# Seven slots for the first seven tiles of field products, and the write and read-back of the embeddings moved on the sync queue

## The chip, the cores and the metric

The kernel runs on one core of a Trainium2 chip. The metric is the device time of one execution, in microseconds (us). The kernel before takes 1382.77 us, the median of three runs (1382.16 to 1386.38).

## What is computed

The program is the dense part of a recommendation model: 39 table lookups, three layers of a compressed interaction network (CIN), and a small tower. Batch 1024, 39 fields, embeddings of 16 numbers, 128 outputs for each CIN layer, all in float32.

```python
e = jnp.stack([tbl_f[ids[:, f]] for f in range(39)], axis=1)      # 1024 x 39 x 16
def _cin_layer(X0, Xi, W, b):
    Wr = W.reshape(H, F0_, Fi)
    return jnp.einsum('hjk,bjd,bkd->bhd', Wr, X0, Xi) + b[None, :, None]
Xi = X0 = e
for W, b in ((W0, b0), (W1, b1), (W2, b2)):
    Xi = _cin_layer(X0, Xi, W, b)
    res.append(Xi.sum(axis=2))
z = jnp.concatenate(res, axis=1)
h = jnp.concatenate([z, dense_ctx], axis=1)
h = relu(h @ W_top1 + b_top1); h = relu(h @ W_top2 + b_top2); y = h @ W_top3
```

## The kernel before

The batch is worked in eight chunks of 128 samples. A chunk has 16 x 128 = 2048 columns (embedding position by sample). The kernel is hand-scheduled: each engine has its own instruction list, written by a function `step(c, ...)` that is called for c = -1 (the start), 0, 1, ..., 7, and every order between engines is a semaphore wait. `steps` (L267) makes these calls.

**Layer 0** multiplies the 39 fields of X0 with each other. The 20 cyclic shifts of the fields are spread over seven *pair tiles* for each half of the columns: tiles 0 to 5 hold three shifts (117 rows), tile 6 holds two (78 rows); tiles 0 to 6 are the first half of the columns and 7 to 13 the second. For one tile:

- SP copies three stretches of 39 rows of X0 (`x0_both`, shifted by 0, 1, 2, ... rows) into the tile's slot, with one DMA for each shift (`pair_tile`, L316, L327; each 39 x 1024 numbers, 156 KB; all of them are copies within on-chip memory). A tile has so three DMAs, and tile 6 has two.
- VectorE multiplies the slot in place with `x0_rep`, which holds X0 three times, unshifted (`first_product`, L721, L728). In later steps GpSimd does it (L423).
- ScalarE rounds the product to its upper part `pairs_hi` (`pair_upper`, L519, L528), and VectorE (`first_lower`, L731, L738), later GpSimd (L434), subtracts to `pairs_lo`. Both have two slots.
- TensorE multiplies both with the folded weights (`layer0`, L891, L904 to L906), six matmuls of 512 columns for a tile, into the PSUM tensor `l0_ps`.

`x0_rep` holds one half of the columns at a time. For the second half SP copies it again (`rep`, L330, L334), when the products of tiles 0 to 6 are made (semaphore `pair_made`). For chunk 0's first half ScalarE's queue issues it (L606).

**Layer 1** is the main work: for each of 16 column blocks, ten groups (`ring`, four PSUM banks) of three matmuls (L1018 to L1020), whose results ScalarE (L627) and VectorE (L814, L818, L822) scale with a column of `xb` and add up. `xb` holds the chunk's embeddings with samples and positions on the partitions. It is made through DRAM: `x0_write` (L337, L341) writes `e_df` to the scratch tensor `x0_dram` in 2048 runs of 39 numbers, 312 KB, and `xb_back` (L343, L350) reads it in the other layout, when the write has landed (`x0_out`). Both engines wait for the read-back (`xb_in`) ahead of step 0's first group.

In step -1, chunk 0's X0 is gathered (GpSimd, L391; 39 tables for chunk 0, then 39 for chunk 1), moved to `e_df` by ScalarE (`move_x0`, L515, L516, semaphore `e_ready`), transposed by TensorE (L929) and taken out of PSUM to `x0_both` (L556, L747, semaphore `x0t_ready`). Then tiles 0 to 6 are made and multiplied, L504 and L709 take the first half of X1 out of `l0_ps`, and tile 7 is made by VectorE (the last product and lower part of step -1). Step 0 then begins with layer 1, and GpSimd makes tile 8, when its 78 gathers are issued.

For chunk 0's tiles 0 to 6 there are `FIRST_SLOTS` = 4 slots: two in `pairs` and two in `x2_r`, which layer 1 needs only later. `pair_slot` (L183) gives slot `i % 4`, so tiles 4, 5 and 6 take the slots of 0, 1 and 2 again; their copies wait (`pair_lo`) until the lower parts of these are made:

```python
if isinstance(chunk, int) and chunk == 0 and i < PAIR_TILES:
    after(sp, pair_lo, i - FIRST_SLOTS + 1)
    after(sp, v_made, 1)
```

SP's list in step -1 is: wait for `x0t_ready`, tiles 0 to 3, `x0_write`, tile 4, `xb_back`, tiles 5 and 6, `rep` for the second half, tile 7. SP works it strictly in order, so that a wait in it holds back all that follows.

Of the kernel before, what the change touches and what calls it, by code (L numbers as in the profile page):

```python
# [4 lines left out]
FIELDS, D, H = 39, 16, 128  # L5
# [4 lines left out]
def build_tower(nc, dense_ctx, ids, tables, W_top1, b_top1, W_top2, b_top2, W_top3, W0, b0, W1, b1, W2, b2, out):  # L10
# [8 lines left out]
    HALF = COLS // 2  # L19
# [3 lines left out]
    PER_TILE = P // FIELDS  # L23
    PAIR_TILES = -(-SHIFTS // PER_TILE)
    SHIFTS_OF = [min(PER_TILE, SHIFTS - PER_TILE * t) for t in range(PAIR_TILES)]
    ROWS_OF = [n * FIELDS for n in SHIFTS_OF]
    FIRST_SLOTS = 4
    BANK = 512
    GROUP = BANK // H
    GROUPS = -(-FIELDS // GROUP)  # L30
# [90 lines left out]
    with ctx:  # L121
# [31 lines left out]
        pairs = sb("pairs", [PER_TILE * FIELDS, 2, HALF])  # L153
# [8 lines left out]
        g_t = sb("g_t", [P, GCOLS, P])  # L162
# [11 lines left out]
        w2_raw = terms[:, :, :, :, :].rearrange("p s a t b -> p (s a t b)")[:, 0:FIELDS * H]  # L174
        w0_raw = x2_r[:, :, :].rearrange("p g h -> p (g h)")[:, 0:FIELDS * FIELDS]
        more_pairs = x2_r[:, :, :].rearrange("p (s g) h -> p s (g h)", s=2)[0:PER_TILE * FIELDS, :, :]
        v_raw = xb[:, :, :, :].rearrange("p s g f -> p (s g f)")[:, 0:SHIFTS * FIELDS]

        ring = ctx.enter_context(nc.psum_tensor("ring", [P, RING, BANK], f32))
# [3 lines left out]
        def pair_slot(chunk, i):  # L183

            if isinstance(chunk, int) and chunk == 0 and i < PAIR_TILES:
                s = i % FIRST_SLOTS
                count = sum(16 * SHIFTS_OF[k] for k in range(s, i + 1, FIRST_SLOTS))
                return pairs[:, s, :] if s < 2 else more_pairs[:, s - 2, :], pair_in[s], count
            s = i % 2
            return (pairs[:, s, :], pair_in[s],  # L190
                    loads(chunk, s) + SLOT_BEFORE[i] + 16 * SHIFTS_OF[TILE[i][1]])
# [70 lines left out]
        def after(eng, semaphore, count):  # L262

            if not isinstance(count, int) or count > 0:
                eng.wait_ge(semaphore, count)
# [29 lines left out]
        def _(sp):  # L295
# [19 lines left out]
            def step(c, odd, layer1, following, previous, gathers):  # L315
                def pair_tile(chunk, i, slot):  # L316

                    half, t = TILE[i]
                    products, loaded, _ = pair_slot(chunk, i)
                    if isinstance(chunk, int) and chunk == 0 and i < PAIR_TILES:  # L320
                        after(sp, pair_lo, i - FIRST_SLOTS + 1)
                        after(sp, v_made, 1)
                    else:
                        after(sp, pair_lo, TILES * chunk + i - 1)
                    for n in range(SHIFTS_OF[t]):
                        s = PER_TILE * t + n
                        sp.dma_start(products[n * FIELDS:(n + 1) * FIELDS, :],  # L327
                                     x0_t(slot)[s:s + FIELDS, half * HALF:(half + 1) * HALF]).then_inc(loaded, 16)
# [8 lines left out]
                def x0_write():  # L337

                    after(sp, e_ready, c + 2)
                    after(sp, xb_in, 16 * (c + 1))  # L340
                    sp.dma_start(x0_dram, e_df[:, :, 0:FIELDS]).then_inc(x0_out, 16)  # L341
# [17 lines left out]
                if following:  # L359
                    if layer1:  # L360
                        x0_write()
                        rep(c + 1, 0, 1 - odd)
                    else:
                        after(sp, x0t_ready, 4)
                    for i in range(PAIR_TILES):
                        pair_tile(c + 1, i, 1 - odd)
                        if not layer1 and i == FIRST_SLOTS - 1:
                            x0_write()
                        if i == (0 if layer1 else FIRST_SLOTS):
                            xb_back()  # L370
                    rep(c + 1, 1, 1 - odd)
                    pair_tile(c + 1, PAIR_TILES, 1 - odd)
# [730 lines left out]
```

## Time and profile before

| | |
|---|---|
| median of three runs | 1382.77 us |
| the profiled execution | 1382.53 us, of it 1380.7 us from its first to its last instruction |
| mean granted TensorE clock | 0.972 |
| busy: TensorE, VectorE, ScalarE, GpSimd | 92%, 79%, 76%, 65% of the span |

A row of the timeline gives the start of a merged run of instructions (us from the start of the span), its length, the engine, the line, operation, and output and input tensors (buffer digits left out of the names: `x_both` is `x0_both`, `x_r` is `x2_r`, `l_ps` is `l0_ps`), the shapes and the count; in brackets the idle time before it and what ended it. On SP's row the length is that of issuing, not of moving data. A row of the table of stretches gives for each engine (TensorE, its weight loads, VectorE, ScalarE, GpSimd) the busy time and the number of instructions, then the granted TensorE clock (1.00 is full, 0.50 is half), the mean busy share of the 16 DMA engines and the GB/s they moved.

### The profile page before, as it was taken

How to read it: one execution, taken by the hardware profiler on the slowest of the kernel's cores; microseconds unless marked ns; L12 is line 12 of the kernel's file. 1: busy time of each engine (PE TensorE's matmuls, PEld its weight loads, DVE VectorE, ACT ScalarE, POOL GpSimd, SP SyncE). 2: the span in 40 equal slices, each digit the busy share in tenths (PEclk: the TensorE clock that was granted, in tenths of full speed). 3: DMA queues.
4: the chain of work that ended last, by engine and by line, in shares of the span. 5: the costliest groups of instructions: out<-in, count | busy, mean ns of one | idle time of the engine just before them, and what ended most of it. 6: DMA issues, size and time to landing. Idle time of an engine off the chain costs nothing. (4 is left out here: it accounts for less than half of the span.)

```text
span 1380.7 us, 23035 instructions
## 1 busy us (share of the span) xinstructions
PE 1276.3 (92%) x6037; PEld 1038.6 (75%) x6037; DVE 1085.2 (79%) x2680; ACT 1053.7 (76%) x3350; POOL 897.6 (65%) x661
## 2 busy tenths in 40 slices
PE   3168999999999999999998999999999999999998
PEld 2146777788877887788876888788777888778877
DVE  4047888978898778977888778987789778887895
ACT  2137888887888878887887878887888878887784
POOL 6787878766777758766885668777585445454100
PEclk7559999999999999999999999999999999999999
DMA  6162412122222411232121222224122222210000
GB/s 222 35 119 70 84 37 61 48 49 66 47 54 53 79 30 45 67 51 54 47 67 38 48 63 50 51 57 74 30 59 54 47 52 57 52 46 21 1 1 0
DMA packets 68859, 75.58 MB, mean 55 GB/s; under 512 B 47441, under 2 KB 53074, under 8 KB 68594
## 3 DMA queue, kind: packets, MB, share of 16 engines
q1 hardware_dynamic: 58582, 70.97, 22.1%
q0 software_dynamic: 9984, 2.58, 1.8%
q8 instruction: 52, 0.85, 0.3%
q14 instruction: 85, 0.70, 0.2%
q10 hardware_dynamic: 156, 0.48, 0.1%
HBM read 12.64 MB, written 2.56 MB: 11 GB/s over the span
## 5 line engine op out<-in xcount | busy, mean ns | idle before, releaser
L627 ACT ACTIVATE terms<-ring,xb 128x128 f32<-128x128 f32 x2944 | 842.7, 401 | 222.9 <-PE ring L1020 210.8
L822 DVE SCALAR_TENSOR_TENSOR terms<-ring,xb,terms 128x128 f32<-128x128 f32 x1792 | 507.6, 343 | 101.4 <-PE ring L1020 97.8
L1018 PE MATMUL ring<-w_hi,x_hi 128*128 128x512 f32 (+1 forms) x1280 | 557.1, 435 | 18.3 <-DVE terms L822 13.2
L1020 PE MATMUL ring<-w_hi,x_lo 128*128 128x512 f32 (+1 forms) x1280 | 498.4, 389 | 0.0
L1019 PE MATMUL ring<-w_lo,x_hi 128*128 128x512 f32 (+1 forms) x1280 | 497.4, 389 | 0.0
L779 DVE TENSOR_REDUCE x_r<-terms 128x32 f32<-128x800 f32 x512 | 488.6, 975 | 0.5 <-DVE terms L822 0.4
L434 POOL TENSOR_TENSOR pairs_lo<-pairs,pairs_hi 117x1024 fp32r<-117x1024 f32 (+1 forms) x104 | 250.5, 2408 | 284.0 <-ACT pairs_hi L528 283.7
L391 POOL DMA_INDIRECT e_in<-in_tbl,idx x312 | 306.3, 982 | 75.8 <-issue 68.6
L1018 PEld LDWEIGHTS ring<-w_hi,x_hi 128*128 128x128 f32 x1280 | 242.0, 189 | 85.8 <-DVE terms L822 29.1
L1020 PEld LDWEIGHTS ring<-w_hi,x_lo 128*128 128x128 f32 x1280 | 240.8, 188 | 52.0
L1019 PEld LDWEIGHTS ring<-w_lo,x_hi 128*128 128x128 f32 x1280 | 243.0, 190 | 43.3
L423 POOL TENSOR_TENSOR pairs<-x_rep,pairs 117x1024 f32<-117x1024 f32 (+1 forms) x104 | 250.7, 2411 | 12.6 <-DMA pairs<-x_both 8.5
L445 POOL TENSOR_TENSOR blocks<-xb,own 128x312 f32<-128x312 f32 x127 | 91.9, 734 | 59.6 <-PE side L918 58.2
L528 ACT ACTIVATE pairs_hi<-pairs 117x1024 fp32r<-117x1024 f32 (+1 forms) x109 | 118.7, 1089 | 14.2 <-DVE pairs L728 14.2
L814 DVE SCALAR_TENSOR_TENSOR terms<-ring,xb,b_rows 128x128 f32<-128x128 f32 x128 | 44.9, 351 | 101.3 <-PE ring L1020 101.0
L940 PEld LDWEIGHTS side<-g_t,w_t 128*128 128x128 f32 x546 | 102.4, 188 | 20.9
L904 PE MATMUL l_ps<-pairs_hi,v_hi 117*128 117x512 f32 (+1 forms) x224 | 99.7, 445 | 17.5 <-DVE pairs_lo L738 12.9
L940 PE MATMUL side<-g_t,w_t 128*128 128x128 f32 x546 | 104.5, 273 | 0.0
L918 PE MATMUL side<-blocks,x_r 128*128 128x320 f32 x252 | 88.9, 434 | 10.7 <-ACT g_t L534 10.7
L905 PE MATMUL l_ps<-pairs_hi,v_lo 117*128 117x512 f32 (+1 forms) x224 | 90.8, 405 | 0.0
L906 PE MATMUL l_ps<-pairs_lo,v_hi 117*128 117x512 f32 (+1 forms) x224 | 90.5, 404 | 0.0
L904 PEld LDWEIGHTS l_ps<-pairs_hi,v_hi 117*128 117x128 f32 (+1 forms) x224 | 43.6, 195 | 31.4 <-DVE pairs_lo L738 16.5
(102 smaller groups left out, 640.3 us busy)
## 6 DMA issues: line engine op xcount, KB each, us to landing
pairs<-x_both SPq DMA_DIRECT2D x312, 156.0 KB
x_rep<-x_both SPq DMA_DIRECT2D x45, 156.0 KB
e_in<-in_tbl,idx POOLq DMA_INDIRECT x312
terms<-in_L_rec_W SPq DMA_DIRECT2D x1, 2496.0 KB, 10.2
x_scratch<-e_df SPq DMA_DIRECT2D x8, 312.0 KB, 8.6
xb<-x_scratch SPq DMA_DIRECT2D x8, 312.0 KB, 5.0
g_t<-in_L_rec_W SPq DMA_DIRECT2D x4, 512.0 KB, 7.7
x_r<-x_both SPq DMA_DIRECT2D x8, 156.0 KB
```

The lines of the kernel that those rows point to most:

```text
L391: nc.gpsimd.indirect_dma_start(e_in[:, f, slot, :], None, tables[f], bass.IndirectOffsetOnAxis(ap=idx[:, f, slot:slot + 1], axis=0)).then_ ...
L423: nc.gpsimd.tensor_tensor(products[0:rows, :], x0_rep[0:rows, :], products[0:rows, :], ALU.mult).then_inc(pair_made, 1)
L434: nc.gpsimd.tensor_tensor(pairs_lo[0:rows, i % 2, :], pair_slot(chunk, i)[0][0:rows, :], pairs_hi[0:rows, i % 2, :].bitcast(f32), ALU.subt ...
L528: nc.scalar.activation(pairs_hi[0:rows, i % 2, :], pair_slot(chunk, i)[0][0:rows, :], ACT.Copy).then_inc(pair_hi, 1)
L627: last = nc.scalar.activation(term(d, ACT_BEFORE[d][g] + i), twos(ring[:, (GROUPS * d + g) % RING, i * H:(i + 1) * H]), ACT.Copy, scale=sc ...
L779: last = nc.vector.tensor_reduce(twos(x2_r[:, d, h]), terms[:, d % 2, a, 0:TERMS[d], :].rearrange("p a t b -> p a b t"), AX.X, ALU.add)
L822: nc.vector.scalar_tensor_tensor(out=acc, in0=y, scalar=scale_of(j, d, odd), in1=acc, op0=ALU.mult, op1=ALU.add).then_inc(dve_unit, 1)
L904: nc.tensor.matmul(acc, v_hi[0:rows, t, :], p_hi, start=(t == 0), stop=False)
L940: last = nc.tensor.matmul(side[:, 1, 0:P], w2_t[:, j * H:(j + 1) * H], g_t[:, j, :], start=(j == 0), stop=(j == FIELDS - 1))
L1018: nc.tensor.matmul(acc, x1_hi[:, x], w1_hi[:, w], start=True, stop=False)
L1019: nc.tensor.matmul(acc, x1_hi[:, x], w1_lo[:, w], start=False, stop=False)
L1020: nc.tensor.matmul(acc, x1_lo[:, x], w1_hi[:, w], start=False, stop=True).then_inc(y_group, 1)
```

## The change

Seven slots instead of four: `FIRST_SLOTS = PAIR_TILES`. The three new slots, `late_pairs`, lie in `g_t`, whose first content, the raw W1, has been read when the last of the three set-up rounds of TensorE is done (`setup_ps` = 3); its next writer comes in the middle of step 0. So tiles 4, 5 and 6 wait for that semaphore in place of `pair_lo`. The write to DRAM moves from behind tile 3 to ahead of the wait for X0's transposes, and the read-back from behind tile 4 to behind tile 6.

```diff
-    FIRST_SLOTS = 4
+    FIRST_SLOTS = PAIR_TILES
...
+        late_pairs = g_t[:, :, :].rearrange("p j b -> p (j b)")[0:PER_TILE * FIELDS, 0:3 * HALF].rearrange(
+            "p (s x) -> p s x", s=3)
...
-                return pairs[:, s, :] if s < 2 else more_pairs[:, s - 2, :], pair_in[s], count
+                products = pairs[:, s, :] if s < 2 else more_pairs[:, s - 2, :] if s < 4 else late_pairs[:, s - 4, :]
+                return products, pair_in[s], count
...
                     if isinstance(chunk, int) and chunk == 0 and i < PAIR_TILES:
-                        after(sp, pair_lo, i - FIRST_SLOTS + 1)
                         after(sp, v_made, 1)
+                        if i >= 4:
+                            after(sp, setup_ps, len(ROUNDS))
...
                         x0_write()
                         rep(c + 1, 0, 1 - odd)
                     else:
+                        x0_write()
                         after(sp, x0t_ready, 4)
                     for i in range(PAIR_TILES):
                         pair_tile(c + 1, i, 1 - odd)
-                        if not layer1 and i == FIRST_SLOTS - 1:
-                            x0_write()
-                        if i == (0 if layer1 else FIRST_SLOTS):
+                        if i == (0 if layer1 else PAIR_TILES - 1):
                             xb_back()
```

SP's list in step -1, from tile 0 to tile 7 and on, before (the x2_r slots are `x_r`, `x_both` is the source of all copies):

```order
L327 DMA pairs<-x_both 39x1024 x6
L327 DMA x_r<-x_both 39x1024 x6
L341 DMA x_scratch<-e_df 2048x1x39
L327 DMA pairs<-x_both 39x1024 x3
L350 DMA xb<-x_scratch 128x16x39
L327 DMA pairs<-x_both 39x1024 x3
L327 DMA x_r<-x_both 39x1024 x2
L334 DMA x_rep<-x_both 39x1024 x3
L327 DMA pairs<-x_both 39x1024 x20
```

and in the changed kernel:

```order
L345 DMA x_scratch<-e_df 2048x1x39
L331 DMA pairs<-x_both 39x1024 x6
L331 DMA x_r<-x_both 39x1024 x6
L331 DMA g_t<-x_both 39x1024 x8
L354 DMA xb<-x_scratch 128x16x39
L338 DMA x_rep<-x_both 39x1024 x3
L331 DMA pairs<-x_both 39x1024 x20
```

The twenty copies of tiles 0 to 6 now stand in one run, with the write ahead and the read behind them.

VectorE's list in step -1 keeps its order: the product of tile i stands ahead of the lower part of tile i-1. Its piece for tiles 4 to 6 in the changed kernel, with the semaphores waited for:

```order
L731 TENSOR_TENSOR g_t<-x_rep,g_t 117x1024 [waits pair_in4,rep_in]
L741 TENSOR_TENSOR pairs_lo<-x_r,pairs_hi 117x1024 [waits pair_used,pair_hi]
L731 TENSOR_TENSOR g_t<-x_rep,g_t 117x1024 [waits pair_in5,rep_in]
L741 TENSOR_TENSOR pairs_lo<-g_t,pairs_hi 117x1024 [waits pair_used,pair_hi]
L731 TENSOR_TENSOR g_t<-x_rep,g_t 78x1024 [waits pair_in6,rep_in]
```

Only the place of the products (`g_t`) and the load semaphores (`pair_in4` to `pair_in6`) are new.

## Rows read from the trace of the kernel before

**Rows 1.** The page: the busiest engine over the span.
```profile
PE 1276.3 (92%) x6037; PEld 1038.6 (75%) x6037; DVE 1085.2 (79%) x2680; ACT 1053.7 (76%) x3350; POOL 897.6 (65%) x661
```

**Rows 2.** Timeline of VectorE from 73 to 113 us.
```profile
74.89 1.23 DVE L728 TENSOR_TENSOR pairs<-x_rep,pairs 117x1024 f32<-117x1024 f32 x1 [0.24 <-DMA pairs<-x_both]
...
79.14 1.23 DVE L728 TENSOR_TENSOR x_r<-x_rep,x_r 117x1024 f32<-117x1024 f32 x1 [1.89 <-DMA x_r<-x_both]
...
82.30 1.23 DVE L728 TENSOR_TENSOR x_r<-x_rep,x_r 117x1024 f32<-117x1024 f32 x1 [0.80 <-DMA x_r<-x_both]
...
89.69 1.23 DVE L728 TENSOR_TENSOR pairs<-x_rep,pairs 117x1024 f32<-117x1024 f32 x1 [5.03 <-DMA pairs<-x_both]
...
95.15 1.22 DVE L728 TENSOR_TENSOR pairs<-x_rep,pairs 117x1024 f32<-117x1024 f32 x1 [3.10 <-DMA pairs<-x_both]
...
97.43 1.22 DVE L728 TENSOR_TENSOR x_r<-x_rep,x_r 78x1024 f32<-78x1024 f32 x1
...
108.77 1.23 DVE L728 TENSOR_TENSOR pairs<-x_rep,pairs 117x1024 f32<-117x1024 f32 x1 [1.68 <-DMA pairs<-x_both]
...
112.26 0.34 DVE L814 SCALAR_TENSOR_TENSOR terms<-ring,xb,b_rows 128x128 f32<-128x128 f32 x1
```

**Rows 3.** Timeline of SP's queue: the issues from 61 to 122 us.
```profile
61.46 10.48 SPq L327 DMA_DIRECT2D pairs<-x_both  x6
71.98 7.51 SPq L327 DMA_DIRECT2D x_r<-x_both  x6
79.54 0.62 SPq L341 DMA_DIRECT2D x_scratch<-e_df  x1
80.27 3.51 SPq L327 DMA_DIRECT2D pairs<-x_both  x3
88.07 0.39 SPq L350 DMA_DIRECT2D xb<-x_scratch  x1
88.56 2.49 SPq L327 DMA_DIRECT2D pairs<-x_both  x3
...
98.72 2.33 SPq L334 DMA_DIRECT2D x_rep<-x_both  x3
101.09 20.68 SPq L327 DMA_DIRECT2D pairs<-x_both  x12
```

**Rows 4.** Timeline of ScalarE: `e_df`'s last part, step 0's begin, tile 8's upper part.
```profile
55.08 0.70 ACT L516 ACTIVATE e_df<-e_in 128x304 f32<-128x304 f32 x1
...
111.00 4.60 ACT L627 ACTIVATE terms<-ring,xb 128x128 f32<-128x128 f32 x16
115.45 1.07 ACT L528 ACTIVATE pairs_hi<-pairs 117x1024 fp32r<-117x1024 f32 x1
```

**Rows 5.** Timeline of TensorE: layer 1's first matmul and its fifth group.
```profile
107.24 0.47 PE L1018 MATMUL ring<-w_hi,x_hi 128*128 128x512 f32 x1 [2.61 <-DVE x_lo L709]
...
112.18 0.51 PE L1018 MATMUL ring<-w_hi,x_hi 128*128 128x512 f32 x1 [0.37 <-ACT terms L627]
```

**Rows 6.** DMA landing times over the run: the write (L341), then the read-back (L350).
```profile
DMA to landing us min/median/max: 8.4/8.6/8.8
...
DMA to landing us min/median/max: 3.9/5.0/5.4
```

**Rows 7.** Stretches of 1 us: begin of X0's copies, and end of step 0's write.
```profile
62.00:63.00 1.00, 1.00 (x12) 1.00 (x11) 0.00 (x0) 0.00 (x0) 0.69 (x2) 1.00 0.17 25
63.00:64.00 1.00, 0.45 (x5) 0.21 (x2) 0.00 (x0) 0.00 (x0) 0.87 (x1) 1.00 0.85 193
...
156.00:157.00 1.00, 0.70 (x4) 0.26 (x3) 0.49 (x2) 1.00 (x5) 1.00 (x1) 1.00 0.09 7
```

**Rows 8.** Timeline of GpSimd: the end of its gathers and tile 8's product.
```profile
107.47 0.23 POOL L409 COPY idx<-ids_sb 128x39 int32<-128x39 int32 x1
111.95 2.67 POOL L423 TENSOR_TENSOR pairs<-x_rep,pairs 117x1024 f32<-117x1024 f32 x1 [4.25 <-DMA pairs<-x_both]
```

**Rows 9.** Timeline of SP's queue in step 0: the write alone on the queue.
```profile
149.75 0.58 SPq L341 DMA_DIRECT2D x_scratch<-e_df  x1
```

## The prediction

> **What bounds the kernel now.** The first view is the page: TensorE is busy for 92% of the span [rows 1], so outside the start and the end only TensorE's work counts, and the change doesn't touch it there. The edits lie in step -1, between 56 and 110 us, where TensorE is often idle because layer 0's tiles come one by one. What counts is when step 0 begins: whatever brings it forward moves all that follows by the same amount, since the rest is paced by TensorE and by waits between engines, not by a clock on the wall. The second view is therefore the timeline of that stretch, engine by engine.
>
> On VectorE [rows 2] the reader sees seven products (L728) that mostly wait for copies ("<-DMA"). Those of tiles 1, 2 and 3 come at 74.89, 79.14 and 82.30 us. That of tile 4 comes only at 89.69, after 5.03 us of idle time, and that of tile 5 at 95.15, after 3.10 us. The third view, SP's queue [rows 3], says why. Tile 4's three copies were issued at 80.27, but directly behind the write to DRAM (79.54). Tile 5's copies stand behind the read-back, which waits for that write to land: SP issued nothing from 83.78 to 88.07. So the two transfers through DRAM stand in the midst of the tiles, and the last tiles pay.
>
> What follows tile 6's product (97.43) is a chain. SP issues `rep` for the second half when this product is made (98.72, L334), then tile 7; that tile's product starts at 108.77 after a wait for its copies; then ScalarE rounds it and starts step 0's terms at 111.00 [rows 4], VectorE at 112.26 [rows 2]. TensorE starts layer 1 at 107.24 [rows 5], but it can fill only four banks before somebody empties one: its fifth group starts at 112.18, released by ScalarE's terms. So step 0 is paced by the chain product 6, `rep`, tile 7, terms, and layer 1's own start has some slack before it.
>
> **The change, part by part.**
>
> *Seven slots.* This removes three waits for `pair_lo`; it adds no instruction. Alone they cost little (tile 4's copies were issued when the queue was free of tile 3's); they matter together with the second edit, which gives twenty copies in a run. How fast does a run land? From tile 1's product (74.89) to tile 3's (82.30), both released by copies, six copies landed in 7.41 us: 1.235 us each. Issuing keeps the same pace: x_r's six took 7.51 us [rows 3]. So after tile 3 at 82.30: tile 4 at 82.30 + 3 x 1.235 = 86.0, tile 5 at 89.7, tile 6, which has two copies, at 92.2. Before, product 6 started at 97.43. That is **5.2 us** earlier. Bounds: the cadence of tile 1 to 2 is 4.25 / 3 = 1.42 us a copy, that of tile 2 to 3 is 3.16 / 3 = 1.05. With eight copies this puts product 6 at 93.6 or 90.7, a gain of 3.8 or 6.7. I take the mean, as both cadences alternate in the same undisturbed run.
>
> Does VectorE, ScalarE or TensorE hold product 6 instead? A product and a lower part take 1.2 us each, 2.4 a tile, less than the 3.7 between landings. The order product i, lower part i-1 also stays, so TensorE gets the tiles as far behind the products as now.
>
> *The chain behind product 6.* Before, product 6 to tile 7's product took 108.77 - 97.43 = 11.3 us, and layer 1's start came 9.8 us after product 6. Neither piece contains work that the change lengthens, except for the read-back (below). So both move up by 5.2.
>
> *A cap by GpSimd.* Tile 8's product is GpSimd's, and GpSimd is bound by its gathers until 107.47 + 0.23 = 107.7. It started at 111.95 after 4.25 us of idle time [rows 8], and was done at 114.62, while ScalarE wanted it at 115.45 [rows 4], 0.83 us later. So step 0 can move up by 4.25 + 0.83 = 5.1 us before ScalarE meets a product that isn't there. I take **5.1** for 5.2; above it, the gain of 6.7 would be worth about 5.1 too, perhaps a little more where ScalarE has slack.
>
> *The write ahead of the copies.* It is issued when `e_ready` comes, at 55.78 [rows 4], instead of at 79.54. X0's copies are issued at 61.46 as before, on the same queue. Covers: the DMA engines are idle there, 25 GB/s in 62 to 63 us, and the copies' data begin to move at about 63.0 (193 GB/s) [rows 7]. The write's own data: in step 0, where it stands alone, it was issued at 149.75 [rows 9], and by 156 to 157 the traffic was down to 7 GB/s [rows 7], so it was over some 6.3 us after its issue. From 55.8 this gives 62.1: no delay. Its landing time of 8.4 to 8.8 us [rows 6] would give 64.6 at the worst: 1.6 us of delay for all tiles. Bounds 0 and 1.6; I take **0.2**, near the row of the traffic, because the copies need the engines and not the write's acknowledgement.
>
> The Trainium skill speaks against this place of the write. "DMA: Bandwidth & Descriptors", section "Queues, rings and completion order", says that each DMA engine takes a ring's descriptors in order, and that a DMA's semaphore increment is a strongly ordered write, which lands only after all earlier writes of that engine. By this rule the first copies could not be reported before the write to DRAM has landed, at 64.6 us; as the second product needs nine copies, and starts only at 74.89, it would cost nothing there, and the sum would stay. The trace agrees with the rule where it matters: tile 4's copies behind the write, due at 86.0 by their cadence, came at 89.7.
>
> *The read-back behind tile 6.* It is issued some 2.7 us ahead of the last landing, as tile 3's last copy was (79.49 against 82.30), so at about 89.6, and lands 3.9 to 5.4 us later [rows 6]: at 93.5 to 95.0. Both engines need it only at 106, when step 0 begins: cover 11 us. What it may delay is `rep`, issued at 92.2 + 1.3 = 93.5 behind it on the queue. Bounds: 0 and 1.5 us (landing at the latest, 95.0, against 93.5). Before, the same read-back stood ahead of tile 5 and 6: from its issue (88.07) to product 6 (97.43, no wait ahead of it) at most 9.4 us for five copies and the read. Five copies alone would take 5 x 1.235 = 6.2 and some 2 us until the first lands, 8.2; so there, too, it cost 1.2 at most. I take **0.2**, as its transfer is mostly over when `rep` starts.
>
> **Sum**: 5.1 - 0.2 - 0.2 = 4.7 us. 1382.53 - 4.7 = **1377.8 us**. The profiled execution is 0.2 us below the median of the three runs (1382.77), which doesn't matter here.
>
> **The rivals.**
>
> *A. The same mechanism, but less than 0.3%.* About 0.3%, 4.1 us, is what a measurement of this kernel can tell from no change. With the slow cadence (product 6 at 93.6, gain 3.8) and half of both delays (0.8 + 0.7), 2.3 us are left: 1380.2. For it: the run before tile 1, with ScalarE's copies beside it, was slow as well (the first nine copies took 11.8 us from 63.0, 1.3 each). Against it: the fast cadence is the latest one seen.
>
> *B. Nothing: step 0 is paced elsewhere.* If GpSimd's gathers end later than 107.5 or the second half's copies are slower than before because tile 8's follow at once, step 0 begins as now: 1382.5. Against: GpSimd's 4.25 us of idle time are ended by a copy, and it is the copies that move.
>
> *C. Slower: the write holds the whole run of copies.* Its place is the head of SP's queue. If the DMA engines work the write's 2048 short runs so slowly, beside GpSimd's gathers, that it still fills the rings when the copies come, then tile 0 and everything behind it move. Its price is the time by which the copies' first data come after 63.0. The point from which it decides: at 5.1 us, first data at 68, nothing is gained, and for 0.3% slower it needs 9.2 us, first data at 72. The nearest row for such a price is what it did to tile 4, 3.7 us; twice that with its full landing time (8.8 from 61.46, so first data at 70.3) gives 1382.5 - 4.7 + 7.3 = 1385.1, and with the read-back's 1.5 in full 1386.6. Against it: 5.7 us of idle queue lie between the write's issue and the first copy.
>
> *D. The change doesn't do what it says.* The order of SP's list shows the twenty copies in a run; the new wait (`setup_ps` = 3) is long met, since ScalarE's list has the three set-up rounds ahead of `move_x0`, and that ends at 55.78 [rows 4]. I give this nothing.
>
> **How the numbers follow.** My forecast (gain above 4.1 us): 0.58. Rival A: 0.26; rival B and other ways to within 0.3%: 0.09. Rival C and what else makes it slower: 0.07. So faster 0.58, same 0.35, slower 0.07. The range: at its low end the fast cadence without both delays, capped by GpSimd, 5.1, with 1 us for slack beyond the cap: 1376.4. At its high end rival A's case with a little more, 1381.0. What lies beyond is B, C, under 2 in 10.
>
> **What would show it right or wrong.** Right: VectorE's products of tiles 4, 5 and 6 at about 86, 89.7 and 92.2, with waits for copies ahead of each; `rep` issued at 93.5; tile 7's product near 103.7; ScalarE's terms from 106; tile 8's product on GpSimd at 107.7 with no idle time for copies. Wrong: product 1 later than 76 (the write delays the run); products 4 to 6 at more than 4.2 us apart (the run is slower than its head); tile 7's product more than 12 us behind product 6 (the read-back holds `rep`); a gap on ScalarE ahead of tile 8's upper part (GpSimd is the next bound). Should all come early and the total not move, it is lost inside step 0, and the forecast's first sentence is wrong.

## The result, and the profile after

The changed kernel takes 1377.61 us, the median of seven runs (1375.86 to 1379.94); the kernel before takes 1382.77 us in the seven runs beside it (1382.09 to 1386.38). The ratio is 0.9957, with a 95% interval of 0.9944 to 0.9970: faster by 0.43%, and by 0.30% at the least of the interval. The forecast was 1377.8.

In the profiled execution the span is 1376.8 us, 3.9 less than before; mean granted clock 0.969; TensorE is busy for 93% of it. The shares of the other engines are the same as before within a point.

VectorE's timeline of step -1 in the changed kernel answers to [rows 2] (products are L731, lower parts L741):

```profile
71.62 1.22 DVE L731 TENSOR_TENSOR pairs<-x_rep,pairs 117x1024 f32<-117x1024 f32 x1 [10.10 <-DMA x_rep<-x_both]
75.61 1.22 DVE L731 TENSOR_TENSOR pairs<-x_rep,pairs 117x1024 f32<-117x1024 f32 x1 [2.77 <-DMA pairs<-x_both]
...
81.85 1.23 DVE L731 TENSOR_TENSOR x_r<-x_rep,x_r 117x1024 f32<-117x1024 f32 x1 [0.24 <-DMA x_r<-x_both]
...
85.42 1.29 DVE L731 TENSOR_TENSOR g_t<-x_rep,g_t 117x1024 f32<-117x1024 f32 x1 [1.21 <-DMA g_t<-x_both]
...
90.02 1.23 DVE L731 TENSOR_TENSOR g_t<-x_rep,g_t 117x1024 f32<-117x1024 f32 x1 [2.18 <-DMA g_t<-x_both]
...
92.30 1.21 DVE L731 TENSOR_TENSOR g_t<-x_rep,g_t 78x1024 f32<-78x1024 f32 x1
...
103.60 1.22 DVE L731 TENSOR_TENSOR pairs<-x_rep,pairs 117x1024 f32<-117x1024 f32 x1 [1.42 <-DMA pairs<-x_both]
```

Products 4, 5 and 6 start at 85.42, 90.02 and 92.30 (before: 89.69, 95.15, 97.43). The waits of 5.03 and 3.10 us have become 1.21 and 2.18. Tile 7's product moved by 5.17, from 108.77 to 103.60.

SP's queue in the changed kernel, beside [rows 3]:

```profile
55.90 0.63 SPq L345 DMA_DIRECT2D x_scratch<-e_df  x1
61.56 9.65 SPq L331 DMA_DIRECT2D pairs<-x_both  x6
71.26 7.37 SPq L331 DMA_DIRECT2D x_r<-x_both  x6
78.73 9.15 SPq L331 DMA_DIRECT2D g_t<-x_both  x8
87.99 1.21 SPq L354 DMA_DIRECT2D xb<-x_scratch  x1
93.59 2.39 SPq L338 DMA_DIRECT2D x_rep<-x_both  x3
```

The twenty copies are issued one behind the other, and `rep` follows product 6 at 93.59, in place of 98.72. ScalarE shows what came next, beside [rows 4]:

```profile
105.83 4.62 ACT L630 ACTIVATE terms<-ring,xb 128x128 f32<-128x128 f32 x16
112.16 1.06 ACT L531 ACTIVATE pairs_hi<-pairs 117x1024 fp32r<-117x1024 f32 x1 [1.71 <-POOL pairs L426]
```

The terms begin at 105.83, 5.17 earlier. But then ScalarE stands idle for 1.71 us until GpSimd's product of tile 8 is there, a wait that the kernel before didn't have. GpSimd's timeline says why, beside [rows 8]:

```profile
109.40 0.23 POOL L412 COPY idx<-ids_sb 128x39 int32<-128x39 int32 x1
109.72 2.41 POOL L426 TENSOR_TENSOR pairs<-x_rep,pairs 117x1024 f32<-117x1024 f32 x1
```

No wait for copies stands ahead of the product any more: the gathers do, and they ended at 109.40 in place of 107.47. Its start, 109.72, with a length of 2.41 gives 112.13, and ScalarE's upper part follows at 112.16. So of the 5.17 us, 3.75 were left when step 0 issued its write to DRAM (146.00, before 149.75 [rows 9]), and 3.9 at the end of the span.

### The profile page after: what moved, and what is told of

The parts are those of the page before. It is cut to its first block and busy times, and to the rows that moved or that the text cites. A ratio compares the mean times of both kernels' runs of the same rounds, so it can differ in the third digit from the quotient of the medians.

```text
span 1376.8 us, 23035 instructions
## 1 busy us (share of the span) xinstructions
PE 1280.5 (93%) x6037; PEld 1043.1 (76%) x6037; DVE 1085.6 (79%) x2680; ACT 1053.5 (77%) x3350; POOL 899.1 (65%) x661
```

## The experiments

Twelve kernels ran; each diff is against the changed kernel. For nine of them and the two kernels compared, these are the starts of product 6 and of tile 7's product, the end of the first gathers (start of `idx`'s copy), the start of ScalarE's terms and the issue of step 0's write, then the span of that profile and the median of all runs, in us:

| kernel | product 6 | product 7 | gathers end | terms | write, step 0 | span | median |
|---|---|---|---|---|---|---|---|
| before | 97.43 | 108.77 | 107.47 | 111.00 | 149.75 | 1380.7 | 1382.77 |
| changed | 92.30 | 103.60 | 109.40 | 105.83 | 146.00 | 1376.8 | 1377.61 |
| e1 order only | 91.94 | 102.84 | 104.89 | 105.06 | 143.86 | 1374.8 | 1377.93 |
| e2 slots only | 97.35 | 108.69 | 107.38 | 110.91 | 149.71 | 1382.2 | 1382.44 |
| e3 write only | 92.81 | 104.17 | 107.47 | 106.39 | 145.22 | 1377.6 | 1379.34 |
| e4 read only | 94.65 | 105.56 | 106.18 | 107.86 | 146.62 | 1377.8 | 1379.45 |
| e5 changed again | 92.38 | 103.51 | 108.05 | 105.73 | 144.72 | 1375.9 | 1377.41 |
| e6 three gathers later | 91.57 | 102.58 | 101.34 | 104.80 | 143.93 | 1376.0 | 1377.07 |
| e7 second `x0_rep` | 92.08 | 98.94 | 102.24 | 103.25 | 143.76 | 1376.3 | 1376.39 |
| e8 write at 61.65 | 91.86 | 103.22 | 107.76 | 105.44 | 144.39 | 1376.7 | 1378.04 |
| e11 ScalarE issues | 96.55 | 107.35 | 101.58 | 109.57 | 148.39 | 1379.4 | 1381.89 |

The kernel before, in the runs beside these, had medians of 1382.59 (e1 to e4), 1382.65 (e5 to e8) and 1382.58 (e11). The times of events come from one profiled execution each, the medians from 5 to 12 executions (seven for the changed kernel and the one before).

### Which part does it: slots, write, read-back

**e1, order only.** Four slots and their waits as before; write and read-back as in the change.

```diff
-    FIRST_SLOTS = PAIR_TILES
+    FIRST_SLOTS = 4
...
+                        after(sp, pair_lo, i - FIRST_SLOTS + 1)
                         after(sp, v_made, 1)
-                        if i >= 4:
-                            after(sp, setup_ps, len(ROUNDS))
```

> Four slots as before; only the write (ahead of X0's copies) and the read-back (behind tile 6) are moved. Theory 1, the two DRAM transfers in the midst of the tiles cost the time and the slots do nothing: tile 5's and 6's copies wait for lower parts 1 and 2, which are made by 81.6 and 84.2, before SP comes to them, so products 4, 5 and 6 start as in the changed kernel (85.4, 90.0, 92.3 us, each within 0.8) and the time is that of the changed kernel, 1376.5 to 1379. Theory 2, the slots carry a good part: products 5 and 6 come 1 us or more later than there and the time is over 1379.5.

Measured: products 4, 5 and 6 at 85.70, 89.52 and 91.94; 1377.93 us, ratio to before 0.9962 (0.9949 to 0.9975). SP's queue in e1:

```profile
61.72 10.37 SPq L330 DMA_DIRECT2D pairs<-x_both  x6
72.14 7.25 SPq L330 DMA_DIRECT2D x_r<-x_both  x6
79.49 5.92 SPq L330 DMA_DIRECT2D pairs<-x_both  x6
85.51 2.18 SPq L330 DMA_DIRECT2D x_r<-x_both  x2
```

There is no gap with four slots either: when SP comes to tiles 4, 5 and 6, the lower parts that it waits for are made. Theory 1 holds: with the new order, four slots do as well as seven.

**e2, slots only.**

```diff
-                        x0_write()
                         after(sp, x0t_ready, 4)
...
-                        if i == (0 if layer1 else PAIR_TILES - 1):
+                        if not layer1 and i == 3:
+                            x0_write()
+                        if i == (0 if layer1 else 4):
```

> Seven slots, but write and read-back where they were (behind tiles 3 and 4). Theory 1: SP still waits at the read-back until the write has landed (about 88), so product 4 at 89 to 90, product 5 at 94.5 to 95.5, product 6 at 97 to 97.8, and the time of before, 1382 to 1384. Theory 2: products 5 and 6 two us or more earlier and 1380 or less.

Measured: products 4, 5, 6 at 89.08, 95.07, 97.35 and 1382.44 us, ratio 0.9997 (0.9988 to 1.0007). It is the kernel before, as theory 1 had it. e1 and e2 together are the cleanest pair of the study: seven slots in the old order bring nothing, four in the new order bring all, so the whole gain lies in the order.

**e3, the write moved alone** (seven slots, `xb_back` behind tile 4), and **e4, the read-back moved alone** (seven slots, `x0_write` behind tile 3).

```diff
# e3
-                        if i == (0 if layer1 else PAIR_TILES - 1):
+                        if i == (0 if layer1 else 4):
# e4
-                        x0_write()
                         after(sp, x0t_ready, 4)
...
+                        if not layer1 and i == 3:
+                            x0_write()
```

> Seven slots, the write ahead of X0's copies, the read-back still behind tile 4. Theory 1: the write is the greater part, as SP no longer waits for it; the read-back's data now lie between tiles 4 and 5: product 4 at 85.4 to 86, product 5 at 90 to 91.5, product 6 at 92.3 to 93.8, time 1377 to 1380. If the read-back's place mattered as much as the write's, product 6 would come after 95.

> Seven slots, the write still behind tile 3, the read-back behind tile 6. Theory 1: tile 4's copies still queue behind the write (product 4 at 89 to 90), but tiles 5 and 6 follow without SP's wait: product 5 at 92.5 to 94, product 6 at 94.5 to 96.5, some 1 to 3 us before the kernel before; time 1379.5 to 1382. If the write's data cost nothing and only SP's wait did, product 4 would come at 86 and all as in the changed kernel.

Measured: e3 1379.34 us, ratio 0.9973 (0.9963 to 0.9983), products at 86.04, 90.54, 92.81; e4 1379.45 us, ratio 0.9975 (0.9965 to 0.9986), products at 89.82, 92.37, 94.65. Each of the moves takes SP's wait for the write's landing away (SP issued nothing for 4.3 us before; in e3 and e4 its issues follow each other within 0.2), and brings about 3.2 us, most of e1's 4.7 in the same series. They don't add up, since the wait can go only once. By the start of the terms, e3 has 4.6 of the 5.2 us and e4 3.1. That e3's median is 1.7 above the changed kernel's is not explained by its start: its terms come 0.6 later, and its write in step 0 even 0.8 earlier. Its profile lost 1.6 us at the very end of the program, as the section on TensorE's clock shows; whether its other executions did too is not known.

e4's VectorE also shows something that the expectation missed in its size:

```profile
89.82 1.23 DVE L732 TENSOR_TENSOR g_t<-x_rep,g_t 117x1024 f32<-117x1024 f32 x1 [4.64 <-DMA g_t<-x_both]
...
92.37 1.23 DVE L732 TENSOR_TENSOR g_t<-x_rep,g_t 117x1024 f32<-117x1024 f32 x1 [0.19 <-DMA g_t<-x_both]
...
94.65 1.22 DVE L732 TENSOR_TENSOR g_t<-x_rep,g_t 78x1024 f32<-78x1024 f32 x1
```

Tile 4's product is 4.4 us later than in the changed kernel, but tile 5's comes 2.55 us after it, not 3.7: the copies that stood behind the write catch up.

### What hides the write

**e8, the write behind the wait for X0**, so that it is issued at 61.65 instead of 55.90, straight ahead of the copies.

```diff
-                        x0_write()
                         after(sp, x0t_ready, 4)
+                        x0_write()
```

> The changed kernel with the write behind the wait for X0 (issued at about 61.5 in place of 55.9), still ahead of the copies on the queue: what the idle time before 61 us hides. Theory (rival C of the prediction at its smallest): the copies' data start 4 to 6 us later, or tile 1's product comes 3 to 5 us later (78.5 to 80.5), product 6 at 95.5 to 97.5, and the gain is mostly gone: 1380.5 to 1383. If the write's small runs cost the copies nothing beside them, product 6 stays at 92.3 and the time at 1377.6.

Measured: product 0 at 74.61 and product 1 at 76.61 (71.62 and 75.61 in the changed kernel), but product 2 at 79.25 and product 6 at 91.86; 1378.04 us, ratio 0.9970 (0.9960 to 0.9980). The expectation was wrong by some 4 us at product 6: the write is absorbed. Tile 4's product still came 1.0 us later than in the changed kernel (86.47), tile 5's and 6's 0.4 earlier. The stretches of e8 (the last two columns are the share of the DMA engines, which the view prints above 1.00 here, and GB/s; I go by the GB/s) show how:

```profile
64.00:65.00 1.00, 0.00 (x0) 0.00 (x0) 0.00 (x0) 0.06 (x1) 0.73 (x1) 1.00 1.57 66
```

From 64 to 68 us, while the write is worked, 66 to 88 GB/s move. Then the copies that SP has meanwhile issued are worked at a higher rate:

```profile
71.00:72.00 1.00, 0.00 (x0) 0.00 (x0) 0.00 (x0) 0.88 (x2) 0.69 (x2) 0.50 0.92 226
```

From 70 to 77 us the DMA engines move 171 to 226 GB/s in e8, 202 on average; the changed kernel's average over the whole run of copies is about 140. So the pace of 1.2 us a copy, from which I extrapolated, is not the most that the DMA engines can do: with a backlog they were faster. A delay at the head of the run was made good in it, one ahead of tile 4 only in part (e4), and one ahead of tiles 5 and 6 that stops the issuing (the kernel before) not at all.

**e11, two queues issue.** ScalarE issues the copies of tile 3 (behind `x0_rep`'s) and of tile 5 (behind W2's last bank); five gathers are put off into step 0 (as in e6 below).

```diff
                     for i in range(PAIR_TILES):
-                        pair_tile(c + 1, i, 1 - odd)
+                        if layer1 or i not in (3, 5):
+                            pair_tile(c + 1, i, 1 - odd)
...
+                def copies_of(i):
+                    products, loaded, _ = pair_slot(0, i)
+                    for n in range(SHIFTS_OF[i]):
+                        act.dma_start(products[n * FIELDS:(n + 1) * FIELDS, :],
+                                      x0_t(0)[PER_TILE * i + n:PER_TILE * i + n + FIELDS, 0:HALF]).then_inc(loaded, 16)
...
```

> The changed kernel, but ScalarE issues the copies of tiles 3 (behind x0_rep's) and 5 (behind W2's last bank), so that SP has 14 in place of 20; five of chunk 1's gathers are issued in step 0. Theory I (the pace of 1.2 us a copy is that of one queue issuing them, and the DMA engines can do some 200 GB/s, 0.8 us a copy): product 6 starts at 86 to 89.5, and the time is up to 1 us below that of the kernel with three gathers put off (1377.1), since TensorE's half-clock tiles are then the bound. Theory E (the DMA engines' rate is the pace): product 6 at 91.5 or later, and the time as that kernel's.

Measured: 1381.89 us, ratio 0.9987 (0.9977 to 0.9997), product 6 at 96.55. Product 6 and the time are later than either theory had them (theory E: the time of e6, 1377.1). The run doesn't tell the two apart, for issuing on ScalarE has a price of its own that I had left out. ScalarE's timeline:

```profile
65.80 7.61 ACTq L563 DMA_DIRECT2D x_r<-x_both  x3
73.46 2.07 ACT L580 ACTIVATE w_t<-ring 128x512 f32<-128x512 f32 x4 [11.93 <-issue]
...
80.37 3.62 ACTq L563 DMA_DIRECT2D g_t<-x_both  x2
84.09 2.00 ACT L536 ACTIVATE pairs_hi<-pairs 117x1024 fp32r<-117x1024 f32 x2 [3.33 <-issue]
```

Three issues took 7.6 us of ScalarE, in which W2's banks stood in PSUM, and tile 0's upper part came at 84.09 (73.26 in the changed kernel); from tile 2 on the tiles were paced by ScalarE, VectorE and TensorE, and none waited for its copies. Tile 1 did, until 79.54 (75.61 in the changed kernel): I read this as tile 3's copies on the other queue taking their share of the DMA engines ahead of it, which no run shows by itself. With two queues issuing, the stretches from 64 to 80 us show 158 GB/s on average, against 144 in the changed kernel from 63 to 79 and the 202 of e8's backlog. What paces the copies, SP's issuing or a limit behind it that holds both queues, stays open.

### What bounds step 0 next: GpSimd, and then TensorE's clock

**e5, the changed kernel again.**

> The changed kernel once more, as it is. Every theory: 1375.9 to 1380 us, product 6 at 91.9 to 92.6. Theory G (GpSimd's gathers before tile 8 end at a time that varies with how they meet VectorE's work): they end elsewhere than at 109.4, anywhere from 104.5 to 109.5; if they end before 107, ScalarE doesn't wait for tile 8's product and the write of step 0 is issued at about 144; if they end after 108, at 145 to 146. Rival (the 109.4 is a property of this order of DMAs): 109.4 within 0.3 again.

Measured: 1377.41 us, ratio 0.9961 (0.9947 to 0.9975). The gathers ended at 108.05, not at 109.40; ScalarE didn't wait for tile 8's product, and of the 5.27 us that the terms had moved, 5.03 were left at step 0's write. So the same program loses from 0.2 to 1.4 us there, with the end of its gathers. The direction is theory G's; the size isn't, since for an end after 108 I had written down 145 to 146 for the write, and it came at 144.72.

**e6, three gathers later.** GpSimd leaves chunk 1's last three tables out of its first 78 gathers and issues them in step 0, behind tile 8's product.

```diff
             for slot in range(2):
-                for f in range(FIELDS):
+                for f in range(FIELDS - 3 * slot):
                     gather(slot, f)
+            later = [(1, f) for f in range(FIELDS - 3, FIELDS)] + [(0, f) for f in range(FIELDS)]
...
```

> The changed kernel, with three of GpSimd's 78 first gathers (chunk 1's last three tables) issued in step 0, behind tile 8's product; 78 gathers and 39 more are still made. Theory G: the gathers ahead of tile 8 end 3.75 us earlier, so its product waits for its copies alone (starts at 106.5 to 107.3), ScalarE never waits for it, and step 0's write is issued at 143.5 to 144.5; time 1376 to 1377.5 and less scatter than the changed kernel. Rival (GpSimd does not bound anything): the same as the changed kernel, 1377.6 within 0.7.

Measured: 1377.07 us, ratio 0.9962 (0.9949 to 0.9976). The mechanism is as expected, with tile 8's product 0.4 us before the stretch that I gave for it: in the trace GpSimd now waits again for copies,

```profile
101.34 0.23 POOL L413 COPY idx<-ids_sb 128x39 int32<-128x39 int32 x1
106.13 2.41 POOL L427 TENSOR_TENSOR pairs<-x_rep,pairs 117x1024 f32<-117x1024 f32 x1 [4.56 <-DMA pairs<-x_both]
```

and the write of step 0 comes at 143.93. But in the medians 0.3 us against e5, beside it on the same chip, is less than the runs scatter. GpSimd as a bound is shown in single traces; that its removal pays in the median is not. In the profiles e6 is 0.8 us ahead of e5 at step 0's write and 1.5 ahead at the write of the last step that makes one (1089.96 against 1091.47), and yet its span is 0.1 longer. The missing 1.6 us lie in the last matmuls of the program, as shown below.

**e7, the chain behind product 6 cut.** X0's copies for the second half go to a fourth part of `g_t`, with a semaphore of their own and no wait for the products; the read-back stands behind tile 7; the copies of tiles 7 and 8 wait for the first two lower parts only; VectorE makes tile 7's product ahead of X1's lower part; five gathers are put off.

```diff
+        late_rep = g_t[:, :, :].rearrange("p j b -> p (j b)")[0:PER_TILE * FIELDS, 3 * HALF:4 * HALF]
...
-                    after(sp, pair_made, PAIR_TILES * (2 * chunk + half))
+                    if not (isinstance(chunk, int) and (chunk, half) == (0, 1)):
+                        after(sp, pair_made, PAIR_TILES * (2 * chunk + half))
...
+                    if not layer1:
+                        xb_back()
...
-                    if (d, g) == (D - 1, 8):
+                    if (d, g) == (D - 1, 1):
                         first_product(d)
...
```

> The changed kernel with the chain behind product 6 cut: X0's copies for the second half go to a place of their own (a fourth slot of g_t) and wait for no product, tile 7's copies follow at once, the read-back stands behind them, VectorE makes tile 7's product ahead of X1's lower part, and five gathers are issued in step 0. Theory: the last chain is then layer 0's last tile, X1 and the first group, so ScalarE's terms start at 103 to 104.5 in place of 105.8 and the time is 1374 to 1376. Rival: the six more copies or tile 7's product in between delay X1's lower part, or the copies for steps beyond come late, and the time is that of the changed kernel or more.

Measured: 1376.39 us, ratio 0.9957 (0.9944 to 0.9971), the lowest median of the kernels that ran more than once, 0.4 above the expected 1374 to 1376, and not told apart from the changed kernel's. Tile 7's product starts 4.7 us earlier, the terms 2.6 (103.25), inside the expected 103 to 104.5; step 0's write only as early as in e6 (143.76). Between e6 and e7 the terms gained 1.55 us and the write 0.17; where the other 1.4 went stands in ScalarE's and TensorE's timelines and the stretches of e7. ScalarE:

```profile
103.25 1.16 ACT L657 ACTIVATE terms<-ring,xb 128x128 f32<-128x128 f32 x4 [1.99 <-PE ring L1050]
105.72 1.15 ACT L657 ACTIVATE terms<-ring,xb 128x128 f32<-128x128 f32 x4 [1.32 <-PE ring L1050]
```

TensorE:

```profile
101.51 0.77 PE L1048 MATMUL ring<-w_hi,x_hi 128*128 128x512 f32 x1 [2.97 <-DVE x_lo L739]
...
106.34 0.63 PE L1050 MATMUL ring<-w_hi,x_lo 128*128 128x512 f32 x1
106.76 0.47 PE L1048 MATMUL ring<-w_hi,x_hi 128*128 128x512 f32 x1
107.07 0.39 PE L1049 MATMUL ring<-w_lo,x_hi 128*128 128x512 f32 x1
```

And the stretches, where the granted clock stands ahead of the last two columns:

```profile
99.00:100.00 1.00, 0.00 (x0) 0.00 (x0) 1.00 (x1) 0.68 (x1) 0.93 (x1) 1.00 0.79 159
100.00:101.00 1.00, 0.00 (x0) 0.00 (x0) 1.00 (x2) 0.80 (x1) 0.98 (x1) 0.54 0.74 200
101.00:102.00 1.00, 0.49 (x1) 0.50 (x2) 1.00 (x2) 0.25 (x1) 0.71 (x1) 0.50 0.53 116
...
105.00:106.00 1.00, 1.00 (x4) 0.75 (x3) 0.64 (x3) 0.28 (x2) 0.86 (x2) 0.50 0.76 197
```

While X1 is taken out of PSUM, TensorE is idle for some 3 us, and the granted clock falls from 2.4 to 1.2 GHz (1.00 to 0.50); layer 1's first four groups then run at half clock, about 1.3 us each (12 matmuls from 101.51 to 106.76), and ScalarE, which is now early, waits for them. In the changed kernel the first two groups are as slow (102.33 to 105.03), but they are hidden behind tile 7's chain: there the fifth group waits for ScalarE, as before:

```profile
107.01 0.50 PE L1021 MATMUL ring<-w_hi,x_hi 128*128 128x512 f32 x1 [0.35 <-ACT terms L630]
```

The clock can also take at the end of the program what was gained at its start. The program's last long piece of TensorE is a row of 78 matmuls of 128 columns. In the changed kernel and in e6 it is:

```profile
1361.27 8.97 PE L1053 MATMUL side<-g_t,w_t 128*128 128x128 f32 x78 [0.53 <-ACT g_t L642]
...
1358.84 10.60 PE L1057 MATMUL side<-g_t,w_t 128*128 128x128 f32 x78 [0.53 <-ACT g_t L646]
```

In e6 the granted clock is 0.62, 0.50, 0.50 and 0.67 in the four stretches of 1 us from 1359 to 1363; in the changed kernel it is 1.00 throughout. The piece took 10.60 us in the profiles of e2, e3, e6, e7 and e8, and 8.97 in the other nine. So a span of the table can hold 1.6 us that come far behind step -1. Without them, all eleven take 1230.4 to 1231.2 us from step 0's write to the end, with them up to 1232.5. So what is gained by step 0's write does travel through the program, within 0.8 us, and can be lost in its last piece. Whether a kernel or chance decides which of the two lengths comes is open, and so is its share in the medians, since only one execution of each kernel was traced.

### What stretches the gathers

The gathers' end scattered from 104.89 to 109.40 with all 78 in place. Gathers that are clearly longer than 0.94 us fall where VectorE makes products and lower parts; in the changed kernel nine of them sum to 8.0 us over that length, before eight to 6.2. GpSimd's longest, in the changed kernel, beside VectorE's product and lower part of 92.30 to 94.65, and the one beside tile 7's product:

```profile
90.21 1.85 POOL L394 DMA_INDIRECT e_in<-in_tbl,idx  x1 [0.30 <-issue]
92.37 3.10 POOL L394 DMA_INDIRECT e_in<-in_tbl,idx  x1 [0.30 <-issue]
95.77 0.94 POOL L394 DMA_INDIRECT e_in<-in_tbl,idx  x1 [0.30 <-issue]
...
103.89 1.75 POOL L394 DMA_INDIRECT e_in<-in_tbl,idx  x1 [0.30 <-issue]
```

The ends of these gathers point to what they wait for. From 56 to 112 us, the fourteen profiles have 125 gathers longer than 0.97 us, and 113 of them end 0.80 to 0.83 us after the end of a product or a lower part on VectorE (here 103.89 + 1.75 = 105.64, with the product over at 104.82; and 92.37 + 3.10 = 95.47, with the lower part over at 94.65). So these gathers look held to the end of a VectorE operation, and some to the end of the next as well. In eight profiles a gather began 0.06 or 0.07 us after product 6, with the lower part right behind, and took 3.10 us; in e4 one began at the same distance (94.72), but VectorE idled for 0.49 us after the product, and it took 1.96. Not every meeting stretches the gather: one that began at 85.45 in the changed kernel, 0.03 behind a product, took 0.94, and there the product was the longer one (1.29 for 1.22). So the sum depends on how the two engines' work falls together, which fits the scatter of the same program in e5.

Three kernels put seven operations of 117 x 1024 more on VectorE, in the 10 us in which it waits for tile 0 (61 to 71 us); their results are used nowhere. **e9**, products with one tensor as both inputs; **e10**, reductions; **e12**, products of two tensors (`g_t` and `w1_hi`).

```diff
+                    if (d, g) == (FIRST_MADE, MADE_MID):
+                        spare = g_t[:, :, :].rearrange("p j b -> p (j b)")
+                        for k in range(7):
+                            after(dve, extra, k)
+                            nc.vector.tensor_tensor(spare[0:PER_TILE * FIELDS, 4 * HALF:5 * HALF],
+                                                    spare[0:PER_TILE * FIELDS, 3 * HALF:4 * HALF],
+                                                    spare[0:PER_TILE * FIELDS, 3 * HALF:4 * HALF], ALU.mult).then_inc(extra, 1)
```

> The changed kernel with seven products of 117 x 1024 more on VectorE (both inputs in on-chip memory, result unused), in the 10 us in which it waits for tile 0's copies. Theory V (a VectorE operation with two such inputs holds up a gather of GpSimd): the gathers there are stretched, some 0.5 to 1 us for each, and they end 4 to 7 us later than without (109 to 116), tile 8's product with them; time 3 to 6 us more. Rival D (the gathers are stretched by the copies' DMA traffic): no gather between 61 and 71 is longer than 0.95, and they end where they did.

> The changed kernel with seven reductions of 117 x 1024 more on VectorE at the same place (one input in on-chip memory, result unused). Theory V: a reduction reads one input, so no gather there is longer than 0.95, and the gathers end as without. Rival (any work of VectorE stretches them): as in the kernel with the products.

> The seven extra products once more, but with two different tensors as inputs (g_t and w1_hi), where the earlier ones had the same one twice. Theory V2 (two different inputs in on-chip memory hold up a gather): four or more gathers between 61 and 71 longer than 0.97 us. Rival (only a gather that meets the start of VectorE's work after idle time is held up): one or two, as with the same input twice.

Measured: with either kind of product the first two gathers beside the seven are stretched (e9: 1.22 and 1.29 us; e12: 1.31 and 1.29), with the reductions none. GpSimd in e12, beside VectorE's seven products of 61.49 to 70.24:

```profile
60.61 1.31 POOL L394 DMA_INDIRECT e_in<-in_tbl,idx  x1 [0.30 <-issue]
62.23 1.29 POOL L394 DMA_INDIRECT e_in<-in_tbl,idx  x1 [0.30 <-issue]
63.82 0.95 POOL L394 DMA_INDIRECT e_in<-in_tbl,idx  x1 [0.31 <-issue]
65.08 0.95 POOL L394 DMA_INDIRECT e_in<-in_tbl,idx  x1 [0.30 <-issue]
```

So theory V (some 0.5 to 1 us for each) came out wrong, as did V2, and the gathers ended no later (107.08 in e9, 107.71 in e10, 106.18 in e12). The copies' traffic alone isn't the cause either, since from 63 to 71 us it ran in e10 without a stretched gather. A product can hold up a gather; a reduction was not seen to. The seven products follow each other every 1.25 us, and so do the gathers (0.95 + 0.30), and they had fallen into step: in e12 each of the seven gathers from 62.23 to 70.11 ended 0.80 to 0.82 us after the end of a product, as the stretched ones do, and in e9 those from 61.92 to 69.81. So the gathers follow the products here too, but the equal periods leave nothing to be seen in their lengths; with the reductions (e10) they keep their own 1.25 us. So the sizes in theories V and V2 fell, but these runs don't refute the hold. A row at another pace, or one without the semaphore wait that keeps these products 1.25 us apart (a product and its lower part start 1.14 apart), would have been the better test, and wasn't tried.

The Trainium skill, "SBUF — State Buffer", section "Who interferes with whom", says that a `tensor_tensor` with both inputs in SBUF contends with GpSimd's reads, that a `tensor_reduce` never does, and infers that such a `tensor_tensor` leaves the writing of a gather's descriptors alone. On the reduction e10 agrees. The held gathers above agree with the contention. Whether the inference holds for a gather is not settled by them, since no run here shows whether it is its reads or the writing of its descriptors that waits.

These three were single executions (1374.64, 1375.23 and 1375.16 us), and the kernel before, with which the first two ran, took 1384.35; their spans can't be compared with the medians. They are not evidence that more work on VectorE helps: at step 0's write (143.71, 144.32, 144.38) they stand where e6 and e8 do, and their further gain is elsewhere: from step 3's write to step 4's they take 162.0 to 162.2 us, the eleven of the table 163.4 to 164.1. No experiment looked into why.

## Why the prediction was right

- *SP's wait and the two transfers in the midst of the tiles are what the last tiles pay for*: right. e1 and e2 show it from both sides.
- *Seven slots cost little alone*: right, but "they matter together with the second edit" was wrong. With the order changed, e1's four slots give the same product times within 0.5 us.
- *1.235 us a copy, product 6 at 92.2, 5.2 us*: product 6 came at 92.30, 5.1 earlier; product 4 at 85.42 for 86.0, product 5 at 90.02 for 89.7. The number held; its reading as the copies' natural rate did not, as e8 shows. One of my own signs of being wrong, products more than 4.2 us apart, came between products 4 and 5 (4.60), and it was only a ripple: 4 had come early, and 6 followed after 2.28.
- *The chain behind product 6 moves as a whole*: product 6 to tile 7's product took 11.30 us, before 11.34, to be compared with my 11.3; `rep` was issued at 93.59 for 93.5. Layer 1's first matmul came 10.0 us behind product 6, before 9.8.
- *The read-back costs 0.2*: tile 7's product was no later behind product 6 than before, so about nothing, within its bounds. It was issued at 87.99, not at 89.6: SP was 4.4 us ahead of product 6, and my 2.7 was mis-sized (by its own row, 82.30 - 79.49, it is 2.8). From 93 to 95 us the DMA engines moved nothing, so its transfer was over when `rep` was issued.
- *The write costs 0.2, hidden by the idle queue*: the cost was about right, the reason only half. Its traffic was over by 62 us as forecast (the DMA share falls from 0.54 to 0.15 at 62), and product 1, at 75.61, came no later than in e2 and e4 (75.80 and 75.71), where the write stands behind tile 3. e8 took the idle time away and lost 3.0 us on product 0 and nothing on product 6. So rival C had a wrong price: I let a delay at the head of the run go through to its end, and one of 3 us didn't.
- *GpSimd's cap of 5.1 us*: the place was right and the size was not. I took the end of the gathers, 107.47, as fixed. It was 109.40 in the profile, because they were stretched by more in all, one of them beside tile 7's product, which now falls among them (103.89, 1.75 us). The gap on ScalarE that I had named as a sign came, and so did rival B's condition, gathers that end after 107.5; but step 0 did not begin "as now", and most of the gain stayed. By my own formula the cap was then 111.95 - 109.72 + 0.83 + 0.26 (a shorter product) = 3.3, and 3.75 were left. In e5 and e1, with earlier ends, 5.0 and 5.9 were left.
- Sum: 4.7 forecast, 5.2 by the medians, 3.9 by the spans of one profiled execution each. Runs of the same program scatter by 4 us, so that the agreement of 1377.8 with 1377.61 is in part luck. "Whatever brings it forward moves all that follows by the same amount" held between the two kernels (3.75 at step 0's write, 3.9 at the end), but not between any two, for the clock at the end of the program: e6's lead of 2.1 us over the changed kernel at that write is 0.8 at the end.

## What to carry to other kernels

Look at an in-order DMA queue for a transfer that the queue's own next steps wait for: here it cost twice, once by its data ahead of others and once by the wait, and moving either end of the pair (issue the write early, read back late) brought two thirds. Before adding buffers to a queue that stalls, check whether the buffer's semaphore is ever the last one: here three more slots changed nothing. And when one start-up chain is shortened, write down the next ones with the times at which they end, here GpSimd's gathers, which took up to 1.4 us of 5.2, and TensorE's half-clock groups, which took 1.4 of e7's 1.55. When a gain at the start doesn't arrive at the end, compare the granted clock and the length of the same piece in both traces before you doubt the gain.

## What the runs showed that I had not expected

- Copies of 156 KB within on-chip memory that land every 1.2 us when issued back to back were worked at 171 to 226 GB/s (one in 0.7 to 0.9 us) when a backlog had formed behind a write of 2048 small pieces (e8). A 3 us delay of the first tile in a run of 20 copies was 1.0 us for the second and nothing for the third.
- Three DMA issues took 7.6 us on ScalarE's queue while SP issued too (e11); the three of `rep` on an otherwise quiet SP queue took 2.4. So most of such an issue's length seems to be waiting, and it held up ScalarE's own work.
- The first 78 gathers of GpSimd ended anywhere from 104.9 to 109.4 us in programs that have the same gathers, and nearly every stretched one ends 0.8 us after a product or a lower part of VectorE. Which of its accesses is held stays open.
- The 78 matmuls near the end of the program took 8.97 us in nine profiles and 10.60 in five, with a granted clock that fell to 0.50 soon after their begin and was back some 4 us later, while TensorE was busy all the time.
